# A recurrence in chunks: the state's products with the next k and q split in two runs, state turns through one bank, experts moved behind them

## The chip, the cores and the metric

One core of one Trainium2 chip. The metric is the device time of one execution in microseconds. The kernel before takes 3703.32 us in the median of 3 runs (3703.04 to 3703.55).

## The reference, cut to what matters

The layer adds three things to its input `x` (2048 tokens, 256 channels): `x` itself, a gated delta-rule attention of 16 heads (128 x 128 state each), and a mixture of 16 experts of which each token takes 4. Both branches read the layer norm of `x`. The change touches the attention's recurrence, which for each head and token is

```
Sk = einsum('bhij,bhj->bhi', St, kt)
err = Sk - vt
Sn = at[..., None] * St - (bt[..., None] * err)[..., None] * kt[:, :, None, :]
ot = einsum('bhij,bhj->bhi', Sn, qt)
```

and, interleaved with it, the experts' products `h = silu(g) * u` and `y = einsum('neh,ech,ne->nc', h, W_down, dense_w)`. All arrays are float32.

## The kernel before, in words

The program has four phases: norm, projections, recurrence, output. The recurrence (`recurrence_phase`) runs over 64 chunks of 32 tokens, m from 0 to 63, with c = m % 2. The first 8 have no expert work; the other 56 are a hardware loop over 7 rounds of 8 chunks. All 16 heads stand side by side in the free dimension, so a chunk's vectors for all heads are tiles of 128 x 512.

In a chunk the recurrence is solved for `z` (the error of each token) with a tree. VectorE goes through four leaves of 8 tokens (`leaf`, L1440), which is a chain of small products and sums. Between leaves TensorE turns the vectors made so far (`level_turn`, L1006), ScalarE copies them out of PSUM (`turned`, L1258), TensorE multiplies them with Gram blocks (`level_sum`, L1016), and VectorE adds the result (`level_k`, L1460, and `level_q`, L1467). `level_k` of level i needs `level_sum` of level i, so VectorE has to wait if TensorE is late.

The state is updated with one chunk's delay. TensorE makes four outer sums (`state_sum`, L1056) into the two banks `bank_z`, VectorE adds them to the state (`state_add`, L1474), ScalarE multiplies the state by the chunk's total decay in four groups of four heads (`scale_state`, L1249), TensorE transposes each group (`state_turn`, L1063) and ScalarE copies it to `stateT` (`turned_state`, L1283). Groups 0 and 1 go through `bank_up`, groups 2 and 3 through `bank_z[0]` and `bank_z[1]`. Then `z_state` (L1039) multiplies the turned state with the next chunk's k and q for all 16 heads, each 64 columns, into both banks of `bank_z`, and `z_cross` (L1047) adds to the same banks what the current chunk contributes. `z_cross` needs `utc`, the turned product `uc` of the chunk's last leaf (L1516, `level_turn` 4). VectorE reads the two banks at the start of the next chunk (L1481 to L1493): for each half of eight heads a product for z, one for zq and the subtraction of v, with which the next chunk's first leaf and its state sums can start.

Experts are cut into eight windows over two chunks. Slot 3 of a chunk is `block_up` (L958: 16 matmuls from `wblk` into `bank_gate`), with a turn of the next rows besides where c is 1; ScalarE applies SiLU (L1219), VectorE multiplies with the second half (L1438).

The order is written out by hand on each engine, and each engine runs its own list strictly in order. Semaphores carry what depends on another engine. At a chunk's end the lists are:

- TensorE: `state_turn` 2, `state_turn` 3, `level_turn` 3, `level_sum` 3, `z_state` (all four state copies awaited), experts, `level_turn` 4, `z_cross`; then, in the next chunk, `gram_heads`, `cross_heads`, `state_sum` 0 and 1.
- ScalarE: scale 2 and 3, copies of state turns 2 and 3, copy of `level_turn` 3, experts (SiLU), copy of `level_turn` 4; then the copies of the Gram products.
- VectorE: `level_k` 3, leaf 3, `uc`, `level_q` 3, experts (product), `leaf_matrix` (`leafm`), `result` (`ob`); then, in the next chunk, the six instructions that make z and zq.
- SP stores the Gram matrix to DRAM and loads its blocks in other shapes, for the chunk after. It waits for ScalarE's copy `gs`.
- GpSimd prepares decays (`prepare`), `kb`, `us` and `wk`, and starts the gathers of expert weights.

Of the kernel before, what the change touches and what calls it, by code (L numbers as in the profile page):

```python
# [59 lines left out]
POOL_STEPS = 13  # L60
DVE_STEPS = 69

# [13 lines left out]
def heads(ap, n=H):  # L76
    return ap.rearrange("p (h t) -> p h t", h=n)
# [372 lines left out]
def recurrence_phase(nc, ps, spill, ospill, betas, xs, ys, wE, xn, xn3, cst, ident, iota, pidx, dense, ones, onesd,  # L450
# [40 lines left out]
    with ExitStack() as ctx:  # L491
# [3 lines left out]
        def counted(name, per):  # L495
            return Counted(ctx.enter_context(nc.semaphore(name)), per)
# [89 lines left out]
        dve_step = counted("dve_step", DVE_STEPS)  # L586
        q_step = counted("q_step", 4)
        kb_ready = counted("kb_ready", 1)
        leaf_ready = counted("leaf_ready", 1)
# [336 lines left out]
        def _(pe):  # L926
# [111 lines left out]

            def z_state(r, c):  # L1039

                pe.wait_ge(st_cp.sem, st_cp.at(r, 0))
                for h in range(H):
                    pe.matmul(bank_z[h // 8][:, (h % 8) * 64:(h % 8 + 1) * 64].rearrange("p (x t) -> p x t", x=2),  # L1043
                              stT[:, h * D:(h + 1) * D], kq3(c)[:, :, h, :], start=(h % 8 == 0), stop=False,
                              skip_group_check=True)
# [17 lines left out]
            def state_turn(m, g):  # L1063

                pe.wait_ge(st_scaled.sem, st_scaled.at(m, g + 1))
                if g == 0:
                    pe.wait_ge(cs_used.sem, cs_used.at(m, 0))
                elif g == 1:
                    pe.wait_ge(st_cp.sem, st_cp.at(m, 1))
                else:  # L1070
                    pe.wait_ge(s_ready.sem, s_ready.at(m, 4))
                bank = bank_up if g < 2 else bank_z[g - 2]
                for x in range(4):
                    mm = pe.transpose(bank[:, x * P:(x + 1) * P], st[:, (4 * g + x) * D:(4 * g + x + 1) * D], ident)
                mm.then_inc(st_mm.sem, 1)
# [42 lines left out]
            def chunk(p, q, b, c):  # L1118
# [34 lines left out]
                    else:  # L1153
                        small_sum(m, 0, 32)
                    state_turn(m, 2)
                    state_turn(m, 3)

                    level_turn(m, 3, u8[1], 1)
                    level_sum(m, 3, c, 1, 1)
                    z_state(r, rc)  # L1160
                    experts(q, b, c, 3)
                    level_turn(m, 4, uc, 4)
                    pe.wait_ge(ut_cp.sem, ut_cp.at(m, 4))
                    z_cross()

            pe.wait_ge(zeros, 2)
            z_state(0, 0)
            z_cross()

# [14 lines left out]
        def _(act):  # L1184
# [98 lines left out]
            def turned_state(m, g):  # L1283

                act.wait_ge(st_mm.sem, st_mm.at(m, g + 1))
                copy(stT[:, g * 512:(g + 1) * 512], (bank_up if g < 2 else bank_z[g - 2])[:]).then_inc(st_cp.sem, 1)

# [7 lines left out]
            def chunk(p, q, b, c):  # L1295
# [35 lines left out]
                turned_state(m, 3)  # L1331
                turned(m, 3, P)
                experts(q, b, c, 3)
                turned(m, 4, 4 * P)

# [27 lines left out]
        def _(dve):  # L1363
            for s in (leaf_ready, z_ready, u_ready, c_used, s_ready, cs_used, o_ready, dve_step, q_step,
                      h_done):
                dve.sem_inc(s.sem, s.per)
# [38 lines left out]
            def result(zq, a, wk, r):  # L1405

                dve.wait_ge(q_step.sem, q_step.at(r, 3))
                dve.wait_ge(o_out.sem, o_out.at(r, 16))
                mul(ob[:], zq, a).then_inc(q_step.sem, 1)
                dve.wait_ge(wk_ready.sem, wk_ready.at(r, 0))  # L1410
                dve.wait_ge(q_step.sem, q_step.at(r, 4))
                add(ob[:], ob[:], wk).then_inc(o_ready.sem, 1)

            def chunk(p, q, b, c):
# [65 lines left out]

                dve.wait_ge(span_ready.sem, span_ready.at(m, 1))  # L1481
                dve.wait_ge(wk_ready.sem, wk_ready.at(m, -1))
                v3 = heads(inb[c][:, 2 * HT:3 * HT])
                p3 = heads(prec[:])
                for x in range(2):
                    dve.wait_ge(z_mm.sem, z_mm.at(m, x + 1))
                    hs = slice(8 * x, 8 * x + 8)
                    zz = bank_z[x][:].rearrange("p (h x t) -> p h x t", h=8, x=2)
                    k1 = mark(mul(z3[:, hs], zz[:, :, 0], p3[:, hs]))
                    mark(mul(zq3[:, hs], zz[:, :, 1], p3[:, hs]))  # L1490
                    need(k1)
                    dve.tensor_tensor(z3[:, hs], z3[:, hs], v3[:, hs], ALU.subtract).then_inc(z_ready.sem, 1)  # L1492
                dve.wait_ge(z_ready.sem, z_ready.at(m, 2))  # L1493
                dve.wait_ge(leaf_ready.sem, leaf_ready.at(m, 1))
# [22 lines left out]
                level_q(3, 8, 24)  # L1517
                experts(3)
                leaf_matrix(r, rc, n + c)
                result(zq[rc][:], a_cur[rc][:], wk[rc][:], m)  # L1520
                assert marks[0] == DVE_STEPS, marks[0]

            for b in range(NTB):
                for c in range(2):
                    chunk(0, None, b, c)
# [274 lines left out]
```

## Time and profile before

| | |
|---|---|
| median of 3 runs | 3703.32 us |
| profiled execution, its own time | 3701.54 us |
| span of its records | 3699.7 us |
| VectorE busy | 2929.4 us, 7421 instructions |
| TensorE matmul busy | 2856.6 us, 17728 instructions |
| GpSimd busy | 1911.5 us |
| ScalarE busy | 1566.9 us |
| mean granted TensorE clock | 0.874 |

The span runs from the first to the last record of one profiled execution; the time around it is 1.8 us. "PE" in the profile is TensorE, "DVE" VectorE, "ACT" ScalarE, "POOL" GpSimd; L with a number is a line of the kernel. Helpers such as `copy` (L1189), `mul` (L1368) and `add` (L1371) record many operations on one line, so the names of the tiles tell them apart. PEclk is the clock granted to TensorE as a share of full speed: 1.00 is 2.4 GHz, 0.50 is 1.2 GHz. `z_state`'s 16 products show as 32 records.

### The profile page before, as it was taken

How to read it: one execution, taken by the hardware profiler on the slowest of the kernel's cores; microseconds unless marked ns; L12 is line 12 of the kernel's file. 1: busy time of each engine (PE TensorE's matmuls, PEld its weight loads, DVE VectorE, ACT ScalarE, POOL GpSimd, SP SyncE). 2: the span in 40 equal slices, each digit the busy share in tenths (PEclk: the TensorE clock that was granted, in tenths of full speed). 3: DMA queues.
4: the chain of work that ended last, by engine and by line, in shares of the span. 5: the costliest groups of instructions: out<-in, count | busy, mean ns of one | idle time of the engine just before them, and what ended most of it. 6: DMA issues, size and time to landing. Idle time of an engine off the chain costs nothing. (4 is left out here: it accounts for less than half of the span.)

```text
span 3699.7 us, 65513 instructions
## 1 busy us (share of the span) xinstructions
PE 2856.6 (77%) x17728; PEld 2240.3 (61%) x17728; DVE 2929.4 (79%) x7421; ACT 1566.9 (42%) x3670; POOL 1911.5 (52%) x2792
## 2 busy tenths in 40 slices
PE   6999997466677777777777777777777777777799
PEld 4888886344455655565556566556555665556466
DVE  3888886788888878887888888888878887888455
ACT  3666665233333333333333333333333333333465
POOL 1555554577755554555555545555545555654222
PEclk7999999677788888888888888888888888988899
DMA  8454354443455544554444554454445544545654
GB/s 320 146 170 152 131 170 155 139 126 111 138 177 155 145 141 140 176 161 141 146 153 141 154 158 151 142 158 143 140 141 177 160 140 145 155 144 154 228 189 138
DMA packets 545239, 578.28 MB, mean 156 GB/s; under 512 B 253440, under 2 KB 461568, under 8 KB 524288
## 3 DMA queue, kind: packets, MB, share of 16 engines
q1 hardware_dynamic: 472944, 307.07, 28.0%
q0 software_dynamic: 18528, 140.79, 11.4%
q10 hardware_dynamic: 53424, 126.51, 10.7%
q8 instruction: 135, 2.21, 0.2%
q14 instruction: 208, 1.70, 0.2%
HBM read 421.63 MB, written 156.84 MB: 156 GB/s over the span
## 5 line engine op out<-in xcount | busy, mean ns | idle before, releaser
L1371 DVE TENSOR_TENSOR z<-z,tmp 128x112 f32<-128x112 f32 (+8 forms) x1984 | 638.2, 322 | 69.9 <-DVE tmp L1368 1.7
L1368 DVE TENSOR_TENSOR tmp<-leafm,z 128x112 f32<-128x112 f32 (+6 forms) x1792 | 575.9, 321 | 64.3 <-DVE z L1371 3.1
L414 DVE SCALAR_TENSOR_TENSOR st<-bank,cw,st 128x256 f32<-128x256 f32 x1152 | 463.0, 475 | 94.7 <-ACT st L380 94.7
L1060 PE MATMUL bank<-kn,utc 128*128 128x512 f32 x512 | 353.4, 829 | 184.8 <-DVE z L1492 184.4
L907 POOL TENSOR_TENSOR us<-z,suf 128x256 f32<-128x256 f32 x64 | 47.4, 741 | 718.2 <-DVE uc L1368 718.2
L345 PE MATMUL bank<-xn,w 128*128 x1536 | 358.3, 382 | 18.3 <-DVEq L400 18.3
L820 POOL TENSOR_TENSOR decay<-decay,inb 128x64 f32<-128x64 f32 (+5 forms) x390 | 295.8, 758 | 139.5 <-DVE leafm L1368 114.1
L970 PEld LDWEIGHTS bank<-xn,wblk 128*112 128x112 f32 x2688 | 349.8, 196 | 22.7 <-issue 20.9
L970 PE MATMUL bank<-xn,wblk 128*112 128x128 f32 x2688 | 361.9, 293 | 0.0
L435 POOL TENSOR_TENSOR st<-st,sg 128x768 f32<-128x768 f32 x129 | 233.5, 1810 | 239.5 <-ACT sg L369 230.4
L1219 ACT ACTIVATE xn<-bank 112x256 f32<-112x256 f32 x168 | 64.5, 384 | 663.4 <-PE bank L970 662.7
L1255 ACT ACTIVATE state<-state,tot 128x128 f32<-128x128 f32 x1024 | 312.8, 389 | 48.0 <-DVE state L1371 29.7
L1043 PEld LDWEIGHTS bank<-inb,stateT 128*128 128x128 f32 x2080 | 315.8, 240 | 27.6 <-issue 21.9
L345 PEld LDWEIGHTS bank<-xn,w 128*128 128x128 f32 x1536 | 291.4, 190 | 63.6 <-issue 18.4
L1043 PE MATMUL bank<-inb,stateT 128*128 128x64 f32 x2080 | 310.8, 322 | 21.7 <-issue 21.7
L1013 PE MATMUL bank<-cst,uc 128*128 128x128 f32 x512 | 113.8, 307 | 259.4 <-DVE uc L1368 259.4
L1025 PE MATMUL bank<-gram,uts 128*128 128x256 f32 x512 | 205.5, 514 | 130.6 <-ACT uts L1189 127.4
L1060 PEld LDWEIGHTS bank<-kn,utc 128*128 128x128 f32 x512 | 121.2, 252 | 300.9 <-DVE z L1492 195.4
L380 ACT ACTIVATE st<-bank,chs,cw 128x256 f32<-128x256 f32 x384 | 189.0, 561 | 179.3 <-PE bank L345 145.3
L352 PE MATMUL bank<-xn,w 128*128 x1024 | 241.9, 378 | 0.0
L1013 PEld LDWEIGHTS bank<-cst,uc 128*128 128x128 f32 x512 | 64.4, 150 | 291.5 <-DVE uc L1368 290.9
L802 POOL TENSOR_TENSOR kb<-inb,nb 128x512 f32<-128x512 f32 x66 | 84.6, 1282 | 288.2 <-PE bank L984 280.1
(175 smaller groups left out, 6029.3 us busy)
## 6 DMA issues: line engine op xcount, KB each, us to landing
spill<-st SPq DMA_DIRECT2D x136, 640.0 KB, 7.1
inb<-spill ACTq DMA_DIRECT2D x66, 1024.0 KB, 5.0
leafm<-leaf_dram SPq DMA_DIRECT2D x65, 896.0 KB
gram<-g_dram SPq DMA_DIRECT2D x130, 256.0 KB, 6.4
grams<-gq_dram SPq DMA_DIRECT2D x65, 384.0 KB
nb<-betas ACTq DMA_DIRECT2D x66, 256.0 KB, 5.5
ospill<-ob ACTq DMA_DIRECT2D x66, 256.0 KB, 2.4
kqd<-kqd_dram SPq DMA_DIRECT2D x65, 256.0 KB
```

The costliest lines, as they stand in the source:

```text
L345: mm = pe.matmul(taps_ps[h % 2][i], w3[i][:, k, cols], xn3[:, k, bass.ds(b * BLK, HALO + BLK)], start=(k == 0), stop=(k == KT - 1))
L352: mm = pe.matmul(gates_ps[h % 2][:, i - A_], w3[i][:, k, cols], xn3[:, k, bass.ds(b * BLK + HALO, BLK)], start=(k == 0), stop=(k == KT - 1))
L414: ins = dve.scalar_tensor_tensor(out=acc, in0=taps_ps[h % 2][i][:, tap:tap + BLK].rearrange("p (c t) -> p c t", c=CPP), scalar=cw[:, w0:w0 ...
L435: pool.tensor_tensor(kqv, kqv, sg3[h % 2], ALU.mult).then_inc(silu_done.sem, 1)
L820: ins = pool.tensor_tensor(column(decay, j)[:, :, 1:], column(decay, j + 1), al[:, :, j + 1:j + 2].broadcast_to([P, NM, n]), ALU.mult)
L970: mm = pe.matmul(bank[0:FP, (2 * x + f) * P:(2 * x + f + 1) * P], wbuf[i][:, lo:lo + FP], xgT[:, k * P:(k + 1) * P], start=(k == 0), stop= ...
L1025: mm = pe.matmul(bank_c[:, g * 256:(g + 1) * 256].rearrange("p (x n) -> p x n", x=2), ut[:, g * P:(g + 1) * P], block, start=True, stop=True)
L1043: pe.matmul(bank_z[h // 8][:, (h % 8) * 64:(h % 8 + 1) * 64].rearrange("p (x t) -> p x t", x=2), stT[:, h * D:(h + 1) * D], kq3(c)[:, :, h ...
L1060: pe.matmul(bank_z[g % 2][:], utc[:, g * P:(g + 1) * P], kn[:, g * 512:(g + 1) * 512], start=True, stop=True).then_inc(s_mm.sem, 1)
L1255: ins = act.activation(own, own, ACT.Identity, scale=tot[c][:, h:h + 1])
L1368: return dve.tensor_tensor(o, x, y, ALU.mult)
L1371: return dve.tensor_tensor(o, x, y, ALU.add)
```

## The change

`z_state` takes a half x of eight heads and waits only for the copies of the state's groups that it reads. TensorE issues the first half between state turns 2 and 3, and the second half where all of it stood. State turns 2 and 3 both go through `bank_z[1]`, so turn 3 waits for ScalarE's copy of turn 2. Experts of slot 3 move to the end of the chunk on all three engines: on TensorE behind `z_cross`, on ScalarE behind the copy of `level_turn` 4, and on VectorE behind the six instructions that make the next z, which now stand in the chunk before (`z_init`, with a semaphore `z_step` of its own). One `z_init` is issued ahead of the first chunk.

```diff
-            def z_state(r, c):
-
-                pe.wait_ge(st_cp.sem, st_cp.at(r, 0))
-                for h in range(H):
+            def z_state(r, c, x):
+
+                pe.wait_ge(st_cp.sem, st_cp.at(r, 2 * x - 2))
+                for h in range(8 * x, 8 * x + 8):
...
+                elif g == 2:
+                    pe.wait_ge(s_ready.sem, s_ready.at(m, 4))
                 else:
-                    pe.wait_ge(s_ready.sem, s_ready.at(m, 4))
-                bank = bank_up if g < 2 else bank_z[g - 2]
+                    pe.wait_ge(st_cp.sem, st_cp.at(m, 3))
+                bank = bank_up if g < 2 else bank_z[1]
...
                     state_turn(m, 2)
+                    z_state(r, rc, 0)
                     state_turn(m, 3)
 
                     level_turn(m, 3, u8[1], 1)
                     level_sum(m, 3, c, 1, 1)
-                    z_state(r, rc)
-                    experts(q, b, c, 3)
+                    z_state(r, rc, 1)
                     level_turn(m, 4, uc, 4)
                     pe.wait_ge(ut_cp.sem, ut_cp.at(m, 4))
                     z_cross()
+                    experts(q, b, c, 3)
...
                 turned(m, 3, P)
+                turned(m, 4, 4 * P)
                 experts(q, b, c, 3)
-                turned(m, 4, 4 * P)
...
+            def z_init(r, c):
+
+                dve.wait_ge(span_ready.sem, span_ready.at(r, 1))
+                dve.wait_ge(wk_ready.sem, wk_ready.at(r, -1))
+                v3, p3 = heads(inb[c][:, 2 * HT:3 * HT]), heads(prec[:])
+                z3, zq3 = heads(z[c][:]), heads(zq[c][:])
+                for x in range(2):
+                    dve.wait_ge(z_mm.sem, z_mm.at(r, x + 1))
+                    hs = slice(8 * x, 8 * x + 8)
+                    zz = bank_z[x][:].rearrange("p (h x t) -> p h x t", h=8, x=2)
+                    mul(z3[:, hs], zz[:, :, 0], p3[:, hs]).then_inc(z_step.sem, 1)
+                    mul(zq3[:, hs], zz[:, :, 1], p3[:, hs]).then_inc(z_step.sem, 1)
+                    dve.wait_ge(z_step.sem, z_step.at(r, 2 * x + 1))
+                    dve.tensor_tensor(z3[:, hs], z3[:, hs], v3[:, hs], ALU.subtract).then_inc(z_ready.sem, 1)
+                dve.wait_ge(z_step.sem, z_step.at(r, 4))
+                dve.wait_ge(z_ready.sem, z_ready.at(r, 2))
...
                 level_q(3, 8, 24)
-                experts(3)
                 leaf_matrix(r, rc, n + c)
                 result(zq[rc][:], a_cur[rc][:], wk[rc][:], m)
+                z_init(r, rc)
+                experts(3)
```

## Rows read from the trace of the kernel before

**Rows 1.** The page: its span, and its part 1, busy time.
```profile
span 3699.7 us, 65513 instructions
...
PE 2856.6 (77%) x17728; PEld 2240.3 (61%) x17728; DVE 2929.4 (79%) x7421; ACT 1566.9 (42%) x3670; POOL 1911.5 (52%) x2792
```

**Rows 2.** Waits of VectorE, 1060 to 3435 us: total us, times, longest.
```profile
DVE xn L1368 <- ACT xn L1219: 116.7, 46, 4.7
DVE tmp L1368 <- PE bank L1025: 113.6, 100, 2.7
```

**Rows 3.** Timeline, end of chunk 27: start, length, engine, line, [idle before <- releaser].
```profile
1872.41 0.66 PE L1074 MATMUL bank<-cst,state 128*128 128x128 f32 x4 [0.29 <-ACT state L1255]
...
1873.43 0.57 ACT L1189 COPY stateT<-bank 128x512 f32<-128x512 f32 x1
...
1873.59 0.66 PE L1074 MATMUL bank<-cst,state 128*128 128x128 f32 x4 [0.52 <-ACT state L1255]
...
1875.16 0.69 PE L1025 MATMUL bank<-gram,uts 128*128 128x256 f32 x2 [0.81 <-ACT uts L1189]
...
1875.69 3.68 PE L1043 MATMUL bank<-inb,stateT 128*128 128x64 f32 x32
1875.89 0.29 DVE L1368 TENSOR_TENSOR tmp<-bank,pre 128x128 f32<-128x128 f32 x1 [0.94 <-PE bank L1025]
...
1879.21 1.95 PE L970 MATMUL bank<-xn,wblk 128*112 128x128 f32 x16
...
1880.20 0.69 DVE L1368 TENSOR_TENSOR uc<-z,sufc 128x512 f32<-128x512 f32 x1
...
1881.79 0.41 DVE L1368 TENSOR_TENSOR xn<-xn,bank 112x256 f32<-112x256 f32 x1
...
1882.59 1.99 PE L1050 MATMUL bank<-cross,utc 128*128 128x256 f32 x8 [0.78 <-ACT utc L1189]
...
1886.85 0.41 DVE L1368 TENSOR_TENSOR z<-bank,prec 128x256 f32<-128x256 f32 x1
...
1889.19 0.74 DVE L1368 TENSOR_TENSOR tmp<-leafm,z 128x112 f32<-128x112 f32 x1
...
1889.21 3.78 PE L1060 MATMUL bank<-kn,utc 128*128 128x512 f32 x4 [3.59 <-DVE z L1492]
```

**Rows 4.** The same view, end of chunk 26.
```profile
1830.98 6.93 PE L1043 MATMUL bank<-inb,stateT 128*128 128x64 f32 x32
...
1835.54 0.69 DVE L1368 TENSOR_TENSOR uc<-z,sufc 128x512 f32<-128x512 f32 x1
...
1837.70 3.42 PE L970 MATMUL bank<-xn,wblk 128*112 128x128 f32 x16
...
1841.16 0.38 ACT L1219 ACTIVATE xn<-bank 112x256 f32<-112x256 f32 x1 [11.09 <-PE bank L970]
1841.58 0.42 DVE L1368 TENSOR_TENSOR xn<-xn,bank 112x256 f32<-112x256 f32 x1 [4.39 <-ACT xn L1219]
...
1847.60 0.73 DVE L1368 TENSOR_TENSOR tmp<-leafm,z 128x112 f32<-128x112 f32 x1
```

**Rows 5.** Windows of 4 us from `uc` on, chunks 1, 26, 27; the clock is PEclk.
```profile
776.80:780.80 4.00, 3.32 (x9) 2.56 (x10) 3.96 (x4) 0.59 (x1) 3.90 (x3) 0.50 0.00 0
...
1836.20:1840.20 4.00, 4.00 (x21) 4.00 (x21) 0.96 (x3) 0.00 (x0) 2.70 (x3) 0.50 0.08 33
...
1880.90:1884.90 4.00, 3.23 (x45) 2.50 (x47) 3.96 (x5) 1.23 (x3) 3.93 (x3) 1.00 0.11 33
```

**Rows 6.** TensorE's timeline at the end of chunk 3.
```profile
857.48 0.98 PE L1013 MATMUL bank<-cst,uc 128*128 128x128 f32 x4 [1.87 <-DVE uc L1368]
859.14 3.78 PE L1050 MATMUL bank<-cross,utc 128*128 128x256 f32 x8 [0.68 <-ACT utc L1189]
```

**Rows 7.** Line L1050 alone, 700 to 1050 us: ns min/median/max.
```profile
L1050 PE MATMUL bank<-cross,utc x72: 380/634/796, 700.5 to 1024.9; 128*128 128x256 f32 x72
```

**Rows 8.** Waits of SP's queue, whole span.
```profile
SPq L717 <- ACT gs L1189: 994.7, 64, 19.9
```

More of the change, by code:

```diff
@@ L60 @@
 POOL_STEPS = 13
-DVE_STEPS = 69
+DVE_STEPS = 65
 class Counted:
@@ L587, in recurrence_phase @@
         q_step = counted("q_step", 4)
+        z_step = counted("z_step", 4)
         kb_ready = counted("kb_ready", 1)
@@ L1164, in chunk @@
                     z_cross()
+                    experts(q, b, c, 3)
             pe.wait_ge(zeros, 2)
-            z_state(0, 0)
+            for x in range(2):
+                z_state(0, 0, x)
             z_cross()
@@ L1285, in turned_state @@
                 act.wait_ge(st_mm.sem, st_mm.at(m, g + 1))
-                copy(stT[:, g * 512:(g + 1) * 512], (bank_up if g < 2 else bank_z[g - 2])[:]).then_inc(st_cp.sem, 1)
+                copy(stT[:, g * 512:(g + 1) * 512], (bank_up if g < 2 else bank_z[1])[:]).then_inc(st_cp.sem, 1)
             def turned_small(r):
@@ L1363, in _ @@
         def _(dve):
-            for s in (leaf_ready, z_ready, u_ready, c_used, s_ready, cs_used, o_ready, dve_step, q_step,
+            for s in (leaf_ready, z_ready, u_ready, c_used, s_ready, cs_used, o_ready, dve_step, q_step, z_step,
                       h_done):
@@ L1412, in result @@
                 add(ob[:], ob[:], wk).then_inc(o_ready.sem, 1)
+            def z_init(r, c):
[3 more added lines that the diff above has]
+                z3, zq3 = heads(z[c][:]), heads(zq[c][:])
+                for x in range(2):
+                    dve.wait_ge(z_mm.sem, z_mm.at(r, x + 1))
[7 more added lines that the diff above has]
+                dve.wait_ge(z_ready.sem, z_ready.at(r, 2))
             def chunk(p, q, b, c):
@@ L1479, in state_add @@
                     add(own, own, bank_z[g % 2][:]).then_inc(s_ready.sem, 1)
[L1481 to L1493, printed above, removed]
                 dve.wait_ge(leaf_ready.sem, leaf_ready.at(m, 1))
@@ L1517, in chunk @@
                 level_q(3, 8, 24)
-                experts(3)
                 leaf_matrix(r, rc, n + c)
                 result(zq[rc][:], a_cur[rc][:], wk[rc][:], m)
+                z_init(r, rc)
+                experts(3)
                 assert marks[0] == DVE_STEPS, marks[0]
+            z_init(0, 0)
             for b in range(NTB):
```

## The prediction, made before the changed kernel was run

> **What bounds the kernel now.** I read the page first: VectorE is busy for 2929.4 of 3699.7 us, TensorE's matmuls for 2856.6, and neither is full [rows 1]. Its chain of waits ends in the output phase and says nothing of the 64 chunks, so I went to the waits of VectorE between 1060 and 3435 us, the 56 chunks that carry expert work. Two matter: 116.7 us for ScalarE's SiLU (46 times, up to 4.7 us) and 113.6 us for the level sums L1025 (100 times) [rows 2]. Then I laid the timelines of two neighbouring chunk ends side by side. I take as zero the end of the product `uc` (L1516), after which the chunk's last transposes can run.
>
> In chunk 27 that is 1880.89 us. VectorE's SiLU product comes at +0.90 without a wait, then `leafm`, `ob`, the six instructions that make the next z from +5.96, and the next leaf at +8.30 [rows 3]. VectorE is never idle in this stretch; TensorE finished `z_cross` at +3.69 and then idles 3.59 us until the new z [rows 3]. In chunk 26 zero is 1836.23: `z_state` takes 6.93 us instead of 3.68, experts 3.42 instead of 1.95, VectorE waits 4.39 us for the SiLU, and the next leaf starts at +11.37 [rows 4]. The difference is TensorE's clock, 0.50 against 1.00 in the four microseconds after zero [rows 5]. Of eight neighbouring ends read in that view three are of the slow kind (0.50 to 0.56), so 21 of 56; at about 4.1 us each (an estimate under chunk 26's 4.39) they make 86 of the 116.7.
>
> One more wait is in every expert chunk: level 3's update (L1464) waits 0.94 us in chunk 27, since the state's fourth group is scaled, turned and copied ahead of level 3's vectors [rows 3]. It starts 0.73 us after L1025 does. So TensorE's order in front of L1025 is on the path, and each microsecond added there is paid.
>
> **The change part by part.**
>
> (a) State turns 2 and 3 through one bank, with eight heads of `z_state` between them. In chunk 27 turn 2 starts at 1872.41, turn 3 at 1873.59, 1.18 us later, when its group is scaled [rows 3]. Now 16 of the 32 matmul records of `z_state` stand between. The 32 take 3.68 us, the sixteen about 1.73 (3.45 us from the first start to the last, halved), after turn 2's four records at 0.11: turn 3 starts 2.17 us after turn 2, 1.0 later than before. The new wait for ScalarE's copy of turn 2 (done at 1874.00, 1.6 us after turn 2 started) is hidden by those products; without them it would cost 0.4. Queued behind turn 3 are level 3's turn, ScalarE's copies and L1025, all of which slide by 1.0, and VectorE waits for them already: 56 x 1.0 = +56 us. Bounds: 0.4 if the products were free, 2.7 if the clock were at its lower level there. I take 1.0, as turn and sum of chunk 27 ran at the upper one. In the first eight chunks VectorE does not wait there; I take 0.7 of the 1.0, +5 us.
>
> (b) The end of a slow chunk. Only 16 records of `z_state` remain after the level 3 sum, they end near -3.4, and `z_cross` no longer stands behind `z_state` and experts. The transposes start at zero, ScalarE's copy goes ahead of the SiLU, and `z_cross` is done by +3.7 with a warm array. VectorE goes on with `leafm`, `ob` and the z products without a stop. Its own work then sets the time, as in chunk 27: 11.37 becomes 8.30, or 3.07 less. The wait removed there is 4.39, so 1.3 us of it doesn't come back: in a fast end `leafm` and `ob` take longer beside GpSimd's products. With the mean wait of 4.1 that leaves 2.8: 21 x 2.8 = -59 us. Bounds: 1.5, if the last transposes find the array cold, and 3.1.
>
> (c) The array is denser just before L1025, so that sum should no longer fall into the low clock in slow chunks. Its pair of records takes 0.69 us warm [rows 3]; all of it cold would be twice that. I take 0.4 each, 21 x 0.4 = -8 us. Bounds 0 and 0.69.
>
> (d) Experts behind `z_cross`, and their VectorE product behind z. This adds a wait where fast chunks had none. TensorE now idles from about -3.4 to zero. The first eight chunks show what follows a shorter pause: 1.87 us idle before the same transposes [rows 6], then a clock of 0.50 [rows 5] and `z_cross` at a median of 634 ns [rows 7]; that chunk's `z_cross` ended 5.5 us after its `uc` (transposes from 857.48, `z_cross` to 862.92). Then experts take 1.95 to 3.42 us and SiLU plus product 0.85 (1841.16 to 1842.00 [rows 4]). VectorE gets there at +7.9, as its z products move up by the 0.41 us of the moved product. With `z_cross` done at 4.9 to 5.5 and experts partly cold (2.0 to 2.8), the leaf starts at 8.3 to 9.2. Over fast ends that is 0 to 0.9; I take 0.35: 56 x 0.35 = +20 us. Bounds: 0 and 1.35 (all of it cold: 5.4 + 3.42 + 0.85 = 9.65).
>
> The Trainium skill, "TensorE: Matmul & The Clock Gate", "HAM oscillation — how this bites in real kernels", says that idle gaps between bursts send the array back to half clock, and advises against making them. The trace agrees: after the 1.87 us pause the clock was 0.50. By that rule taken strictly, the new pause in each chunk makes (d) dearer; that is the cold rival below.
>
> (e) What starts later: the next Gram products, 2 to 3 us in fast chunks, so ScalarE's `gs` copy, its loads and stores, and all DMAs that SP issues after it. SP waited 994.7 us for `gs` in 64 turns, 15.5 each [rows 8], and slow chunks had it that late already; 0. State sums start when z is ready (before: 3.59 us of idle ahead of them, now experts fill it); 0 again. GpSimd's `us` waited for `uc` and nothing for experts; 0. If any cover is gone it costs up to 2 us a chunk.
>
> (f) After the last chunk the final `block_down` waits for the moved product, 8.6 instead of 3.7 after zero: +5 us. The extra z made for a chunk that doesn't exist lies in VectorE's wait there.
>
> Sum: 56 + 5 - 59 - 8 + 20 + 5 = +19 us. On the profiled execution's 3701.5 us this gives 3720.5; the median of the runs is 1.8 us above that execution, so 3722.
>
> **The rivals.**
> - *Faster: the next chunk gains.* TensorE runs without a pause from `z_cross` to the first experts, so the state sums, which take 3.78 us in chunk 27 [rows 3], run warm. Level 3 holds at least 56 x 0.94 = 53 us of its 113.6; I put it at 65, as slow chunks wait longer. Beside that and the 86 us of slow ends, 31 + 49 = 80 us of the waits in [rows 2] hang on the chunk's first half. Half of it gone is -40: 3682. For it: the idle 3.59 us ahead of L1060 [rows 3]. Against it: part of the waits comes back at level 3.
> - *Balance.* (a) and (d) cost as much as (b) and (c) give, e.g. 0.7 in (a) instead of 1.0: within 7 us, 3702. About 0.2%, or 7 us, is what can be told from no change.
> - *Slower: cold experts.* The pause keeps the clock at 0.50 through `z_cross` and experts in most chunks. The place is VectorE's SiLU wait, now ahead of the leaf; the price is up to 1.35 a chunk, 56 x 1.0 = 56 in place of 20: 3758. It decides from where experts end later than +7.0.
> - *The clock falls in all chunks also at turn 3* (a at 2.7): 3800 and more. Against it: the stretch from turn 2 to L1025 is at 1.00 in fast chunks, and gets fuller. 0.02, held in the cold rival's chance.
>
> **How the numbers follow.** Forecast 0.42, by itself 3711 to 3742. Faster 0.27, balance 0.17, cold 0.14. Faster by over 0.2%: 0.27; within: 0.17; slower: 0.42 + 0.14 = 0.56. The range of 3688 to 3762 leaves out the far half of the first rival and the dearest cold cases. The clock's phase in each chunk is the widest unknown: it repeated over eight chunks, and any shift changes which chunks meet it.
>
> **What would show it.** (a) Turn 3 starts 2.2 us after turn 2 instead of 1.2, and VectorE's wait for L1025 grows from 113.6 to about 165 us. (b) No wait of 4 us for the SiLU. (d) `z_cross` records near 600 ns instead of 379, and waits of 0 to 1 us for the SiLU just before the leaf. (f) the tail some 5 us longer. I am wrong on the sign if the level 3 wait stays near 0.9, or if the waits for level sums 1 and 2 fall by more than 20 us in total; wrong on the size if the SiLU wait is over 1 us in most chunks.

## The result, and the profile after

| | before | after |
|---|---|---|
| median | 3703.44 us (3703.04 to 3706.17, 4 runs) | 3762.94 us (3750.64 to 3774.97, 4 runs) |
| profiled execution | 3701.54 us | 3760.88 us |
| mean granted TensorE clock | 0.874 | 0.871 |

The changed kernel takes 1.016 times as long (95% interval 1.0147 to 1.0173), 59.5 us more. The forecast was 3722 us, the range 3688 to 3762: the sign was right, the size three times too small, and the median lies just above the range.

The page of the changed kernel, its span and part 1. It answers to [rows 1].

```profile
span 3759.0 us, 65606 instructions
...
PE 2858.4 (76%) x17728; PEld 2248.0 (60%) x17728; DVE 2934.6 (78%) x7427; ACT 1567.7 (42%) x3670; POOL 1919.1 (51%) x2792
```

VectorE is busy 5.2 us longer and TensorE 1.8 us. The rest of the 59 us must be waiting. So the next view is the waits of VectorE, 1060 to 3490 us, in the changed kernel (waited for, total us, times, longest); it answers to [rows 2].

```profile
DVE tmp L1373 <- PE bank L1026: 183.9, 122, 4.6
DVE leafm L1373 <- DMA leafm<-leaf_dram: 82.6, 19, 8.0
DVE tmp L1373 <- issue: 19.6, 6, 3.8
DVE xn L1373 <- ACT xn L1224: 16.7, 27, 3.2
```

The wait for ScalarE's SiLU has nearly gone, 116.7 to 16.7. The level sums, L1026 now, went from 113.6 to 183.9. The second row has no counterpart before: VectorE waits 82.6 us for a transfer, the load of the next chunk's Gram blocks (`leafm`), in only 19 of 56 chunks, up to 8.0 us at once. The third row is the back edge of the hardware loop (the return to the loop's start, six times). Before, in the same view, it was this row:

```profile
DVE z L1368 <- issue: 28.6, 6, 4.9
```

Together these four are 302.8 us, against 258.9 for the three that were there before, +43.9; with the busy time 49, and about 7 us come behind the last chunk. Some 3 us are left over.

The end of chunk 27 in the changed kernel, timeline (start, length, engine, line, operation, idle before and its releaser). It answers to [rows 3]; zero, the end of `uc`, is 1898.08.

```profile
1888.60 0.66 PE L1077 MATMUL bank<-cst,state 128*128 128x128 f32 x4 [0.30 <-ACT state L1260]
1889.10 1.90 PE L1044 MATMUL bank<-inb,stateT 128*128 128x64 f32 x16
1890.83 0.61 PE L1077 MATMUL bank<-cst,state 128*128 128x128 f32 x4
...
1892.36 0.69 PE L1026 MATMUL bank<-gram,uts 128*128 128x256 f32 x2 [0.81 <-ACT uts L1194]
...
1893.09 0.29 DVE L1373 TENSOR_TENSOR tmp<-bank,pre 128x128 f32<-128x128 f32 x1 [2.46 <-PE bank L1026]
...
1898.14 0.66 PE L1014 MATMUL bank<-cst,uc 128*128 128x128 f32 x4 [3.35 <-DVE uc L1373]
1899.47 3.44 PE L1051 MATMUL bank<-cross,utc 128*128 128x256 f32 x8 [0.68 <-ACT utc L1194]
1900.84 2.02 DVE L1373 TENSOR_TENSOR leafm<-leafm,decay 128x1792 f32<-128x1792 f32 x1 [1.79 <-DMA leafm<-leaf_dram]
1902.75 1.91 PE L971 MATMUL bank<-xn,wblk 128*112 128x128 f32 x16
...
1906.70 0.42 DVE L1373 TENSOR_TENSOR xn<-xn,bank 112x256 f32<-112x256 f32 x1 [0.19 <-DVE z L1432]
1907.04 0.27 DVE L1373 TENSOR_TENSOR tmp<-leafm,z 128x112 f32<-128x112 f32 x1
```

Three things stand here. Turn 3 starts 2.23 us after turn 2 (1888.60 to 1890.83), it was 1.18. VectorE waits 2.46 us for level sum 3 instead of 0.94. TensorE idles 3.35 us before the last transposes, and `z_cross` then takes 3.44 us instead of 1.99: the array is cold. But it is done at +4.83, experts start at once and end at +6.58, and VectorE gets to its expert product at +8.62 with 0.19 us of idle time before it. The 1.79 us wait for `leafm` is the new one. In one thing chunk 27 is not typical: its experts end early. `z_cross` is cold in all 56 expert chunks (granted clock 0.50 to 0.57 over it), and experts end later than +7.0 in 47 of them, at +7.9 in the median. This is line L1051 alone (count, then ns min/median/max), which was 380/634/796 in the first eight chunks before [rows 7]:

```profile
L1051 PE MATMUL bank<-cross,utc x448: 380/631/796, 1069.1 to 3487.0; 128*128 128x256 f32 x150
```

Where the new wait comes from is seen some 40 us earlier, at the start of a chunk. Chunk 50 has the longest one. Its timeline from 2864.43, the end of the `uc` before:

```profile
2873.98 0.37 ACT L1194 COPY gs<-bank 128x256 f32<-128x256 f32 x1 [0.79 <-PE bank L1035]
2874.38 3.14 SPq L718 DMA_DIRECT2D gram_dram<-gs  x4
2876.64 0.34 ACTq L1197 DMA_DIRECT2D inb<-spill  x1
...
2882.73 3.65 SPq L729 DMA_DIRECT2D leaf_dram<-gram_dram  x6
...
2904.83 0.37 SPq L753 DMA_DIRECT2D leafm<-leaf_dram  x1
2905.18 0.69 DVE L1373 TENSOR_TENSOR uc<-z,sufc 128x512 f32<-128x512 f32 x1
...
2914.88 2.03 DVE L1373 TENSOR_TENSOR leafm<-leafm,decay 128x1792 f32<-128x1792 f32 x1 [8.04 <-DMA leafm<-leaf_dram]
```

And chunk 31, where nothing waits for it:

```profile
2035.14 0.37 ACT L1194 COPY gs<-bank 128x256 f32<-128x256 f32 x1 [0.83 <-PE bank L1035]
2035.54 1.79 SPq L718 DMA_DIRECT2D gram_dram<-gs  x4
2037.81 0.36 ACTq L1197 DMA_DIRECT2D inb<-spill  x1
2038.54 3.69 SPq L729 DMA_DIRECT2D leaf_dram<-gram_dram  x6
```

In both, SP stores the Gram matrix as soon as ScalarE's `gs` is there, and ScalarE issues the 1 MB load of `inb` 2.3 us later. In chunk 31 SP's next step, the first store of leaf blocks, which waits until the Gram stores have landed, comes 3.0 us after `gs` (2035.51 to 2038.54); in chunk 50 it comes 8.4 us after it (2874.35 to 2882.73). Everything that SP issues later slides by those 5 us, to the load of `leafm`, which in chunk 50 is issued only as `uc` is made, and which VectorE can use 10 us after that. The DMA view of four microseconds, first chunk 50 from 2874 on (queue: packets, MB, share; then the issue, KB each, median us to landing), then chunk 31 from 2035 on:

```profile
q10 hardware_dynamic: 285, 0.48, 50.8%
q1 hardware_dynamic: 288, 0.07, 7.5%
q8 instruction: 1, 0.02, 2.3%
...
gram_dram<-gs SPq DMA_DIRECT2D x4, 32.0 KB, 4.7
```

```profile
q10 hardware_dynamic: 155, 0.35, 34.2%
q1 hardware_dynamic: 576, 0.13, 14.7%
...
gram_dram<-gs SPq DMA_DIRECT2D x4, 32.0 KB, 2.0
```

q1 is SP's queue, q10 ScalarE's. In chunk 50 one packet of instruction code (q8, 16 KB) falls in the same four microseconds, only half of the Gram stores' 576 packets start, and they take 4.7 us to land instead of 2.0.

Counted in the traces over the 56 expert chunks ("late": SP's first leaf store more than 4.4 us after `gs`; "code packet near": a q8 packet from 1 us before to 3 us after `gs`):

| | late, near | late, not near | on time, near | on time, not near | wait of VectorE for `leafm` |
|---|---|---|---|---|---|
| before | 1 | 0 | 7 | 48 | 0 |
| after | 21 | 0 | 8 | 27 | 82.6 us |

No store was late without such a packet. Of the 21, five are late by little (first leaf store 4.5 to 5.1 us after `gs`) and cost nothing. In the other 16 it comes 6.8 to 8.6 us after `gs`, each time with a packet that began 0.1 to 0.8 us after `gs`; the `leafm` load is then issued 28.0 us after `gs` in the median, against 23.0 in the chunks on time, and VectorE waits in each of these 16, 79.9 us of the 82.6. The one late store before (7.6 us) had enough time left. What changed is that `gs` ends 8.4 to 10.1 us after the last `uc` in 49 chunks, and later still in the other seven; before it was 5.0 to 5.3 in 28 of them and 8.8 to 10.3 in the other 28. With it the meetings with code packets rose from 8 to 29.

### The profile page after: what moved, and what is told of

It reads as the page before. It is cut to its first block and busy times, and to the rows that moved or that the text cites. A ratio compares the mean times of both kernels' runs of the same rounds, so it can differ in the third digit from the quotient of the medians.

```text
span 3759.0 us, 65606 instructions
## 1 busy us (share of the span) xinstructions
PE 2858.4 (76%) x17728; PEld 2248.0 (60%) x17728; DVE 2934.6 (78%) x7427; ACT 1567.7 (42%) x3670; POOL 1919.1 (51%) x2792
## 5 line engine op out<-in xcount | busy, mean ns | idle before, releaser
L1373 DVE TENSOR_TENSOR tmp<-leafm,z 128x112 f32<-128x112 f32 (+6 forms) x1792 | 556.5, 311 | 80.6 <-issue 19.6
L1014 PE MATMUL bank<-cst,uc 128*128 128x128 f32 x512 | 134.6, 358 | 474.8 <-DVE uc L1373 474.8
L1014 PEld LDWEIGHTS bank<-cst,uc 128*128 128x128 f32 x512 | 72.9, 171 | 520.2 <-DVE uc L1373 520.2
L971 PEld LDWEIGHTS bank<-xn,wblk 128*112 128x112 f32 x2688 | 362.2, 199 | 31.0 <-issue 18.6
L1061 PE MATMUL bank<-kn,utc 128*128 128x512 f32 x512 | 321.4, 761 | 61.7 <-DVE z L1432 61.3
L1026 PE MATMUL bank<-gram,uts 128*128 128x256 f32 x512 | 209.8, 524 | 123.7 <-ACT uts L1194 119.7
L1051 PE MATMUL bank<-cross,utc 128*128 128x256 f32 x520 | 241.5, 643 | 43.2 <-ACT utc L1194 43.2
L1044 PEld LDWEIGHTS bank<-inb,stateT 128*128 128x128 f32 x2080 | 256.6, 198 | 25.4 <-issue 21.7
L1044 PE MATMUL bank<-inb,stateT 128*128 128x64 f32 x2080 | 255.4, 278 | 21.5 <-issue 21.5
L1194 ACT COPY stateT<-bank 128x512 f32<-128x512 f32 x256 | 148.5, 580 | 265.6 <-PE bank L1077 249.3
```

Of the source, the lines that this page charges most:

```text
L971: mm = pe.matmul(bank[0:FP, (2 * x + f) * P:(2 * x + f + 1) * P], wbuf[i][:, lo:lo + FP], xgT[:, k * P:(k + 1) * P], start=(k == 0), stop= ...
L1051: mm = pe.matmul(bank_z[g // 2][:, (g % 2) * 256:(g % 2 + 1) * 256], utc[:, g * P:(g + 1) * P], cross[:, g * 256:(g + 1) * 256], start=Fal ...
L1061: pe.matmul(bank_z[g % 2][:], utc[:, g * P:(g + 1) * P], kn[:, g * 512:(g + 1) * 512], start=True, stop=True).then_inc(s_mm.sem, 1)
L1373: return dve.tensor_tensor(o, x, y, ALU.mult)
```

## The experiments

Every kernel was timed beside the kernel before on the same chip. Ratios are to that one, with their 95% interval.

**e1: the changed kernel, with the 1 MB load out of the way.** If the wait for `leafm` comes from Gram stores caught in that load, the load can be moved alone: ScalarE issues it a few microseconds later.

```diff
                 # ScalarE, in a chunk
+                experts(q, b, c, 0)
+                turned(m, 1, P)
                 act.wait_ge(a_cp ...)
                 load(c, spill[...])
                 act.wait_ge(kb_ready ...)
                 load_beta(c, m + 2)
-                experts(q, b, c, 0)
-                turned(m, 1, P)
```

> The changed kernel, with ScalarE's issue of the next inputs' load (inb, 1 MB) and of nb moved behind its experts of slot 0 and the copy of level_turn 1. Theory A (in the changed kernel the Gram stores go out just ahead of this load and their last packets are caught in it, so that SP's whole chain and leafm are late): VectorE's wait for the leafm load falls from 82.6 us to under 10, the stores are followed by the first leaf store within 1.5 us in all chunks, and the time falls by 60 to 85 us, from 3763 to 3678 to 3703. Theory B (the Gram products are merely too late, the chain has no slack left whatever the load does): the wait stays at 60 to 90 us, time 3750 to 3775. Theory C (the pause of TensorE and its clock make the change slow): within 10 us of 3763 as well, with the clock's pattern as it was.

3680.98 us (3675.97 to 3681.70, 4 runs), ratio 0.9938 (0.9922 to 0.9955): 82 us faster than the changed kernel. Waits of VectorE in it:

```profile
DVE tmp L1373 <- PE bank L1026: 174.2, 123, 4.0
...
DVE xn L1373 <- ACT xn L1224: 15.5, 30, 2.1
DVE leafm L1373 <- DMA leafm<-leaf_dram: 14.3, 6, 3.0
```

The wait for `leafm` falls to 14.3 us, 68.3 less (under 10 was expected), and the one for level sums by 9.7. The load now follows `gs` by 6.1 to 8.3 us. Code packets still fall near `gs`, in 35 of 56 chunks, but only 10 stores are late, and by less: the last of them 4.8 us after `gs`, where it was 8.6, and SP's longest wait for its Gram stores is 2.6 us instead of 5.2. So it takes the packet and the load together. With the load still in its old place the changed kernel takes 82 us more. This is the main cause.

**e5: the load behind the landed stores.** The same suspicion, taken away in another manner: ScalarE waits until the Gram stores have landed, then loads.

```diff
                 act.wait_ge(a_cp ...)
+                act.wait_ge(gram_out.sem, gram_out.at(m + 1, 16 * GRAM_OUT))
                 load(c, spill[...])
```

> The changed kernel with one more wait on ScalarE: the load of inb is issued only once this chunk's four Gram stores have landed, otherwise at the same place. It takes away the overlap of the two transfers and nothing else. Theory A: as with the late load, the leafm wait is under 10 us and the time 3678 to 3710. Theory B: no change, 3750 to 3775, or slower, as ScalarE waits some 1 to 2 us per chunk.

3701.49 us (3695.50 to 3707.21, 10 runs), 0.999 (0.998 to 1.0001). The wait for `leafm` is 4.8 us in 4 places. Of the 82 us, 61 come back; most of the rest goes to ScalarE, whose queue now stands while the stores land, and VectorE waits 32.0 us for SiLU instead of e1's 15.5.

**e2: part (a) alone.** The kernel before with the split of `z_state` and the shared bank, and nothing else.

```diff
+                    pe.wait_ge(st_cp.sem, st_cp.at(m, 3))
-                bank = bank_up if g < 2 else bank_z[g - 2]
+                bank = bank_up if g < 2 else bank_z[1]
...
                     state_turn(m, 2)
+                    z_state(r, rc, 0)
                     state_turn(m, 3)
                     level_turn(m, 3, u8[1], 1)
                     level_sum(m, 3, c, 1, 1)
-                    z_state(r, rc)
+                    z_state(r, rc, 1)
                     experts(q, b, c, 3)
```

> The kernel before with part (a) alone: z_state in two runs of eight heads, state turns 2 and 3 through one bank; experts and z stand where they stood. Theory A: VectorE's wait for level sum 3 grows by about 56 x 1.0 us as in the changed kernel (its waits for L1025/L1026: 113.6 to about 170), the Gram products are as early as before so there is no wait for leafm; the SiLU waits of slow ends (88 us) shrink, as less of z_state stands before the experts: 3680 to 3730. If the split costs nothing at level 3, the time falls below 3660.

3706.89 us (3705.21 to 3707.84, 10 runs), 1.0011 (1.0001 to 1.002). It looks like nothing, and is three things. The page's part 1, and two waits of VectorE:

```profile
PE 2803.3 (76%) x17728; PEld 2179.0 (59%) x17728; DVE 2950.0 (80%) x7421; ACT 1564.4 (42%) x3670; POOL 1942.2 (52%) x2792
...
DVE tmp L1372 <- PE bank L1025: 172.3, 109, 2.8
DVE xn L1372 <- ACT xn L1223: 39.6, 22, 2.5
```

The wait for level sums rises by 58.7 us, as worked out in (a). The SiLU wait falls by 77.1: only eight heads of `z_state` stand behind level sum 3, so experts come earlier, and TensorE's busy time is 53 us less at a clock of 0.888, so they are warm. VectorE's own busy time rises by 20.6. 58.7 - 77.1 + 20.6 = +2.2, and +3.6 was measured. The next leaf starts 8.2 to 8.3 us after `uc` in 49 of 56 chunks, in 28 before. So the split by itself cures slow chunk ends; the new end does not need it for that, and pays for it.

**e3: the new end alone.** The changed kernel with `z_state` in one piece and its two banks back.

```diff
                     state_turn(m, 2)
-                    z_state(r, rc, 0)
                     state_turn(m, 3)
                     level_turn(m, 3, u8[1], 1)
                     level_sum(m, 3, c, 1, 1)
+                    z_state(r, rc, 0)
                     z_state(r, rc, 1)
```

> The changed kernel without part (a): state turns 2 and 3 through bank_z[0] and bank_z[1] as before, all of z_state behind level sum 3; the new end of the chunk stays. Theory A: level 3's wait returns to about 70 us from 133, while the Gram products stay late and the wait for leafm stays at 50 to 100 us: 3763 less 60 is 3703, range 3685 to 3720. Theory C (clock): z_state fills most of the pause before uc, the clock at z_cross is as high as before and the time falls by more than 80 us, below 3683.

3685.94 us (3678.26 to 3694.86, 8 runs), 0.9954 (0.9942 to 0.9966).

```profile
DVE tmp L1371 <- PE bank L1026: 115.4, 123, 2.9
DVE leafm L1371 <- DMA leafm<-leaf_dram: 75.0, 16, 7.1
```

Level sums are back at 115.4 us, so their growth belongs to (a). The wait for `leafm` stays, 75.0 us, with 18 late stores, all 18 with a code packet near: it belongs to the new end, which starts the Gram products later, and not to the split. From here to the changed kernel, (a) costs 77 us.

**e4: the late load on the kernel before.** What does moving the load give where nothing waits for `leafm`? The edit is e1's.

> The kernel before with the load of inb issued late, and nothing else: the control for the late load. Theory A: before had no wait for leafm, since its Gram stores were done before the load in fast chunks, so the late load gives nothing: 3690 to 3712. If the late load had a gain of its own (less contention for VectorE's chain, say), this falls by 15 us or more.

3696.50 us (3686.84 to 3706.50, 6 runs), 0.9975 (0.9958 to 0.9991): 7.5 us, by the interval 3 to 16. Of e1's 82 us, then, about that much is general.

**e6: the new end alone, with the late load.** e3 and e1 together.

> The changed kernel without part (a), so with the new end of the chunk alone, and with the late load. Theory A: the two repairs add up. From the end alone (3686, leafm wait 75 us) the wait goes to under 15: 3612 to 3640. If the two are not additive (another wait takes the place), 3650 or more.

3625.92 us (3620.43 to 3632.76, 4 runs), 0.9789 (0.9771 to 0.9806): 78 us faster than the kernel before and the fastest here. Waits of VectorE:

```profile
DVE tmp L1371 <- PE bank L1026: 114.3, 123, 3.0
...
DVE xn L1371 <- ACT xn L1222: 35.2, 51, 3.2
...
DVE leafm L1371 <- DMA leafm<-leaf_dram: 14.0, 8, 3.8
```

It is 60 us below e3, which differs by the late load alone. e6 and e1 differ by part (a) alone: 3680.98 - 3625.92 = 55 us. From the kernel before to the changed one it is then -78 (new end and late load), +55 (part a), +82 (load back in its old place), which is 3704 to 3763. The parts are not independent: the load in its old place costs 60 us without (a) and 82 with it, and (a) 55 us with the late load and 77 without.

**e7: a quarter of `z_state` between the turns.** If (a) costs what stands ahead of level sum 3, half the products should cost half. e6 with part (a), four heads between the turns and twelve later.

```diff
                     state_turn(m, 2)
+                    z_state(r, rc, 0, 0, 4)
                     state_turn(m, 3)
                     level_turn(m, 3, u8[1], 1)
+                    z_state(r, rc, 0, 4, 8)
                     level_sum(m, 3, c, 1, 1)
-                    z_state(r, rc, 0)
                     z_state(r, rc, 1)
```

> The changed kernel with the late load, and with the first eight heads of z_state cut in two: heads 0 to 3 between state turns 2 and 3, heads 4 to 7 between level turn 3 and level sum 3, where TensorE waits some 0.8 us for ScalarE. Theory A: what (a) costs at level 3 is TensorE time put where there is no gap; in gaps the same products cost 0.4 to 0.6 us a chunk instead of 1.0, so 3681 less 20 to 35: 3640 to 3665. If the price is the wait for the copy of turn 2 and not the products, no change from 3681.

3656.36 us (3653.32 to 3665.04, 4 runs), 0.9874 (0.9857 to 0.989). It is 30 us above e6, against 55 for eight heads, and the wait for level sums is 142.0 us, between 114.3 and 174.2. TensorE's timeline at the end of its chunk 27:

```profile
1852.93 0.66 PE L1077 MATMUL bank<-cst,state 128*128 128x128 f32 x4 [0.30 <-ACT state L1261]
...
1854.66 0.63 PE L1077 MATMUL bank<-cst,state 128*128 128x128 f32 x4 [0.23 <-ACT stateT L1195]
...
1856.21 0.69 PE L1026 MATMUL bank<-gram,uts 128*128 128x256 f32 x2
```

The time is as expected, the reason is another. Four heads end before ScalarE's copy of turn 2 does, so turn 3 waits for the copy and starts 1.73 us after turn 2, in the median of the 56 chunks too. It is the shared bank and not half of the heads that sets this. Level sum 3 then ends 0.53 us later than in e6 (3.97 us after turn 2 starts, against 3.44), and 56 x 0.53 = 30 us. With eight heads it ends at 4.45, and 56 x 1.01 = 57, measured 55. So what is paid is the delay of level sum 3. The four heads behind `level_turn` 3 lie in the time in which TensorE would wait for ScalarE's copy anyway: the level sum has no idle time before it, 0.81 us elsewhere.

**e8: one bank, no split.** e6 with turns 2 and 3 through one bank and all of `z_state` behind level sum 3. It prices the bank's wait, put at 0.4 us a chunk, or some 22 us, in (a).

```diff
-                else:
+                elif g == 2:
                     pe.wait_ge(s_ready.sem, s_ready.at(m, 4))
-                bank = bank_up if g < 2 else bank_z[g - 2]
+                else:
+                    pe.wait_ge(st_cp.sem, st_cp.at(m, 3))
+                bank = bank_up if g < 2 else bank_z[1]
```

> The changed kernel with the late load, state turns 2 and 3 through one bank, but all of z_state behind level sum 3: the wait for ScalarE's copy of turn 2 alone, without products in front of turn 3. Turn 3 then starts 0.4 us later than with two banks (copy done 1.6 us after turn 2 starts, against 1.18). Theory A: level 3's wait is 0.4 x 56 = 24 us above e6, time 24 us above e6, 3636 to 3664. If the bank's wait were the whole price of (a), this is at 3675 or more.

3706.03 us (3700.36 to 3712.37, 10 runs), 1.0008 (0.9998 to 1.0018). A clear miss: 80 us above e6 instead of 24. Its waits of VectorE, and TensorE's timeline before a `uc`:

```profile
DVE tmp L1373 <- PE bank L1026: 180.1, 112, 4.0
...
1996.74 0.66 PE L1077 MATMUL bank<-cst,state 128*128 128x128 f32 x4 [1.06 <-ACT state L1260]
1998.46 0.63 PE L1077 MATMUL bank<-cst,state 128*128 128x128 f32 x4 [1.07 <-ACT stateT L1194]
...
2000.01 1.22 PE L1026 MATMUL bank<-gram,uts 128*128 128x256 f32 x2 [0.81 <-ACT uts L1194]
2001.02 6.93 PE L1044 MATMUL bank<-inb,stateT 128*128 128x64 f32 x32
```

The gap before turn 3 is 1.07 us, only 0.55 more than in [rows 3]. The gaps around it, 1.06 us before turn 2 and 0.81 before the level sum, are not new: the first stands at 1.05 in every second chunk of the kernel before. Here level sum 3 takes 1.22 us instead of 0.69 and `z_state` 6.93 instead of 3.68, the lengths that go with a clock of 0.50. Counted over the 56 chunks, the granted clock falls somewhere between turn 2 and the end of level sum 3 in 39, in 15 of e6 and in 1 of e7. The mean clock of the run is 0.837, that of e6 0.869, and the median record of `z_state` is 421 ns against e6's 275. The SiLU wait is 63.7 us, in e6 35.2.

So the eight heads between the turns in the changed kernel do two things: they delay level sum 3 by a microsecond, and they fill the gap that the shared bank opens. With nothing in that gap the shared bank costs more than they do. That the longer gap is what lowers the clock is best seen against e7. Turn 3 starts 1.73 us after turn 2 in both, and the level sum 3.28 and 3.27 us after it in the rows shown; but e7 has products in the gaps, its mean clock is 0.878, and it is 50 us faster. By e7, 30 of e8's 80 us are the delay of level sum 3, and the other 50 go with the lower clock. No run holds the gaps and changes the clock alone. The Trainium skill, "TensorE: Matmul & The Clock Gate", "HAM oscillation — how this bites in real kernels", describes the same picture of idle gaps between bursts putting the array back to half clock; the trace agrees: 0.837 with the longer gap against 0.869.

**e9: VectorE's part of the move alone.** e3 with TensorE's experts back in front of `level_turn` 4 and ScalarE's SiLU in front of its copy; only VectorE has them behind z.

```diff
+                    experts(q, b, c, 3)
                     level_turn(m, 4, uc, 4)
                     ...
                     z_cross()
-                    experts(q, b, c, 3)
```

> Of the new end only VectorE's part: the six z instructions ahead of the experts' product. TensorE and ScalarE keep the order before (experts ahead of level turn 4), all of z_state in one piece, two banks, load as before. Theory A: the wait for the SiLU goes (116.7 to under 45), but in slow ends z_cross is still late (done at 8.7 after uc), so z waits there instead and the next leaf starts near 10.0 instead of 11.4; the Gram products stay early, so no wait for leafm. 21 x 1.4 = 30 us: 3674, range 3655 to 3690. If VectorE's move were all of the gain of the new end, this would be under 3640, what the end alone gives with its leafm wait repaired (3626).

3671.95 us (3666.64 to 3677.25, 4 runs), 0.9911 (0.989 to 0.9932), 14 us faster than e3.

```profile
DVE z L1371 <- PE bank L1051: 30.7, 24, 2.0
DVE leafm L1371 <- DMA leafm<-leaf_dram: 21.8, 6, 6.7
```

VectorE no longer stands at the SiLU while z could go on; its wait there is 10.6 us, from 116.7 before. The slow ends are shorter, not gone: `z_cross` is done only at +7.5 to +8.7 in 27 chunks, as TensorE has experts in front of it again, and VectorE waits 30.7 us in front of z. The wait for `leafm` is 21.8 us, 75.0 in e3, where none was expected: `gs` comes early again (5.0 to 5.3 us after `uc`) in 25 chunks only, and 6 stores are late by more than 3 us.

**e10: TensorE's and ScalarE's part alone.** e3 with VectorE's expert product in front of the z instructions.

```diff
+                experts(3)
                 z_init(r, rc)
-                experts(3)
```

> The end-only kernel (no part a, load as before) with VectorE's experts' product behind ob but ahead of the z instructions. TensorE's experts run after z_cross, so VectorE waits for the SiLU before z and not after: SiLU ready at 6.1 to 8.2 after uc against VectorE's arrival at 5.5, then z takes 2.3. Theory A: the next leaf starts 1 to 2.5 us later in all 56 chunks, 3686 + 56 to 140 = 3742 to 3826, less what the leafm wait (75 us) gives back, as the end of the chunk comes later anyway: 3710 to 3780. If VectorE's place of the product doesn't matter, 3686.

3733.63 us (3722.44 to 3756.57, 6 runs), 1.0089 (1.0061 to 1.0117). The SiLU wait is 140.1 us in 69 places. With experts last on TensorE and their product early on VectorE, VectorE waits in nearly every chunk, and the kernel is slower than before by 30 us, with only 14.3 us of it at `leafm`. So VectorE's move gains alone (e9) and the other two lose alone. Whether these two add anything to VectorE's once `leafm` is in time is not shown, as e9 was not run with the late load.

## Why the prediction was right or wrong, point by point

**(e), put at 0: this is the step that failed. It cost 82 us by e1 (60 by e3 and e6, where (a) is absent; some 7.5 of either by e4 are the late load's own gain), more than the whole loss of 59.5.** The prediction saw that the Gram products, `gs`, and all DMAs of SP would start later, and costed it at nothing, because SP waits 15.5 us for `gs` in each turn [rows 8] and slow chunks had `gs` that late already. That wait of SP shows that SP is early, not that what it issues is early. The wait stays, 966.8 us in 64 turns, 15.1 each, while VectorE waits 82.6 us for `leafm`. The row of SP's waits that grew is the one for the Gram stores to land:

```profile
SPq L729 <- DMA gram_dram<-gs: 122.0, 57, 5.2
```

Before it was 78.5 us, longest 4.6; in e1 it is 69.8, longest 2.6. The slow chunks were no proof either. Counted in the trace before, from the issue of the `leafm` load to the instruction on VectorE that needs it there were 19 us in the median of the 28 chunks with an early `gs`, and 13 us in the 28 with a late one; after it is 11 us over all 56, waits included, and in chunk 50 VectorE could use the load only 10 us after its issue. So slow chunks had a late `gs` with some cover left, and now all chunks have the late `gs` and less cover. This distance should have been read, chunk by chunk. Then a code packet that sets the Gram stores 5 us back goes straight into VectorE's time. "If any cover is gone it costs up to 2 us a chunk" was the right question, and nearly the right price: 82 us in 56 chunks is 1.5 each in the mean, though 8 at worst. But it stood in neither the sum nor a rival.

**The sign was right by luck.** Without the `leafm` wait the same change is faster than before: e1 takes 3680.98 us, 22 less, where the forecast's own terms said 19 more. By e1 and e6 the parts are +55, -78 and +82, against the forecast's +61, -42 and 0; the gain that was put too small hid 36 of the missing 82.

**(a), put at +61: right, size and reason.** Turn 3 starts 2.23 us after turn 2 (forecast 2.17). The wait for level sum 3 alone went from 68.9 to 126.4 us, +57.5 where 56 was forecast. The wait for all level sums was to go from 113.6 to about 165 and went to 183.9, or 174.2 in e1. The price by e1 and e6 is 55 us, and e7 shows that it follows the delay of level sum 3. With the load in its old place (e3 to the changed kernel) it is 77 us; where the 22 between the two come from no run separates. The shared bank's own wait is hidden by those heads, as said. Without them it was put at 0.4 us a chunk; turn 3 is 0.56 us later, which cost 30 us in e7, and 80, 1.4 a chunk, in e8, where the clock fell with it.

**(b), (c), (d), (f), together put at -42: right in kind, too small.** e6 has them with the late load, and measures -78; e4 gives the late load 7.5 of that. Counted in the trace, from the kernel before to e6: the SiLU wait at chunk ends 88.8 to 24.7 us, the same wait in the chunk's other slots 27.9 to 10.5, level 3's wait 68.9 to 52.8, the loop's back edge 28.6 to 18.5, against `leafm` +14.0 and the first levels some +16. In (b) the slow ends were to give 2.8 us of each 4.1; the 1.3 that was not to come back was there in e2, where VectorE's busy time rises by 20.6 us, but not in e6, where it falls by 7.8. The warm `z_cross` at +3.7 did not come either: in the changed kernel it is done at +4.8 to +5.6, as (d) had it, and VectorE still has no wait for it. (c) came as said: from turn 2 to the end of level sum 3 the mean granted clock is at least 0.9 in 53 of 56 chunks of the changed kernel, in 41 before. The waits in other slots and the back edge were not in the sum at all.

**(d), put at +20: near, a little dearer.** The array is cold in `z_cross` (median 631 ns, forecast near 600). In 28 of the 36 chunks where `leafm` is in time the leaf starts 8.7 to 8.9 us after `uc`, in the middle of "8.3 to 9.2", but 0.5 to 0.6 later than the 8.2 to 8.3 of a fast end before, where 0.35 was taken. The cold experts rival had nearly the right time (3758), and half of its mechanism happened: experts end later than +7.0, its own mark, in 47 of 56 chunks. Its price did not. VectorE reaches its product at +8.3 to +8.6 and not at +7.9, the SiLU wait ahead of the leaf is mostly 0.2 to 0.4 us and never over 0.8, and SiLU waits are 16.7 us in total where it wanted 56. So its mark could not decide, and its time was chance.

**(f), put at +5: about right.** The last `uc` comes 52 us later than before (ends at 3482.4 against 3430.4); the tail and what follows are the other 7 of 59.

**The rivals.** The faster one said that the next chunk gains through warm state sums; level waits rose instead. Even without `leafm`'s wait, e1 is 22 us faster than before: +55 from (a) and -78 from the new end with the late load. Balance did not occur. None of the rivals had a transfer in it, and those that made the change slower asked only about TensorE's clock.

## What to carry to other kernels

When a change starts a chain of transfers later, read its cover at its far end: the time from the last load's issue to the instruction that needs it, in the chunk with least of it. An idle issuing queue at the chain's head says nothing of this. Look also at which large transfer is issued just behind small ones that others wait for, as moving that transfer by a few microseconds can be worth more than the reordering: here 60 to 82 us. When a new wait opens a gap in one engine, put independent work into it: e7 and e8 have the same delay and differ by 50 us. And try a reordering on each engine alone: here VectorE's part gained 31 us (e9), and the other two without it lost 30 (e10).

## What the runs showed of the hardware

- Four stores of 32 KB landed in 2.0 us, in the median, with a 1 MB load from another queue issued 2.3 us after `gs` (chunk 31). They took 4.7 us when a 16 KB instruction-code packet had begun 0.8 us after `gs` besides (chunk 50). All 21 late cases had such a packet near `gs`, none of the 27 without one was late. In e1, where the load comes 6.1 to 8.3 us after `gs`, 35 chunks had such a packet, and the latest first leaf store came 4.8 us after `gs`, against 8.6. The Trainium skill, "DMA: Bandwidth & Descriptors", "Queues, rings and completion order", says that each of the DMA engines goes round-robin between the queue rows it has work for, a packet at a time; how that made up the 5 us no run here shows.
- This program keeps fetching its code: 135 packets of 16 KB on q8 in the span, before and after alike. They cost time where they fell on a short chain: 29 of 56 chunks had one near `gs` after the change, 8 before.
- A bank shared by two transposes, a new wait of half a microsecond a chunk, cost 30 us with products in the gaps (e7, mean clock 0.878) and 80 us without (e8, 0.837, `z_state` at 6.93 instead of 3.68 us in the chunk shown).
- VectorE's busy time for the same chunks differs with the order of the engines: 2929.4 us before, 2950.0 in e2, 2921.6 in e6, which has one z more to make. Which instructions stretch beside what, no run isolates.
